# AdaLN modulation per batch row, its router logits inside the attention loop, and the first key tile's products among the mixes

**Profile.** The page is one execution under the profiler, slowest core; times in us unless marked ns, Lnnn a source line. Parts: engine busy times, 40 slices in busy tenths (PEclk is TensorE's granted clock), DMA queues, the critical chain, the costliest instruction groups (busy, mean ns, idle before and its releaser), DMA issues.

```text
span 1841.6 us, 44109 instructions
## 1 busy us (share of the span) xinstructions
PE 1587.8 (86%) x15760; PEld 1399.1 (76%) x15760; DVE 1150.8 (62%) x5104; ACT 991.9 (54%) x3427; POOL 206.6 (11%) x247
## 2 busy tenths in 40 slices
PE   6876959999976599999846579999999999999989
PEld 3443649999975599999825478888888888888888
DVE  5996441111114433233245799999999999999985
ACT  4876212332324011111044678878888888888873
POOL 0000011111115111111051000000000000000000
PEclk9997569999995699999977789999999999999999
DMA  7000165555645477777452000000000000000000
GB/s 214 24 2 1 47 225 175 179 204 173 195 143 165 171 252 255 248 250 270 171 189 89 1 2 5 5 2 5 5 5 5 5 5 5 5 5 2 5 5 10
DMA packets 91021, 171.50 MB, mean 93 GB/s; under 512 B 7989, under 2 KB 43701, under 8 KB 90422
## 3 DMA queue, kind: packets, MB, share of 16 engines
q1 hardware_dynamic: 83990, 150.07, 24.1%
q0 software_dynamic: 6816, 18.62, 3.3%
HBM read 152.15 MB, written 16.52 MB: 92 GB/s over the span
## 4 chain that ended last, share of the span: by engine, by line
PE 41%; DVE 34%; ACT 9%; issue 3%; DMA 2%; POOL 1%; DVEq 0%; ACTq 0%; POOLq 0%
PE banks L1143 12%; PE banks L891 8%; PE banks L875 7%; DVE att L1722 5%; DVE hs L1470 4%; ACT tokens L1669 4%; ACT weights L1669 4%; PE banks L1168 4%; DVE att L1716 3%; DVE hs L1465 3%; DVE weights L1731 2%; DVE weights L1511 2%; PE banks L1603 2%; PE banks L641 2%; DVE hs L1457 1%
## 5 line engine op out<-in xcount | busy, mean ns | idle before, releaser
L1603 PE MATMUL banks<-weights 128*128 128x256 f32 x1024 | 254.3, 393 | 12.0 <-DVE weights L1731 12.0
L1577 PEld LDWEIGHTS banks<-weights 128*128 128x128 f32 x2048 | 253.7, 196 | 11.5 <-issue 5.6
L1577 PE MATMUL banks<-weights 128*128 128x128 f32 x2048 | 255.4, 280 | 5.5 <-ACT weights L1588 5.5
L1631 PEld LDWEIGHTS banks<-att 128*128 128x128 bf16 x6144 | 211.8, 102 | 34.5 <-DVE att L1722 22.2
L1631 PE MATMUL banks<-att 128*128 128x32 bf16 x6144 | 217.2, 197 | 10.9 <-DVE att L1722 10.6
L1603 PEld LDWEIGHTS banks<-weights 128*128 128x128 f32 x1024 | 187.8, 193 | 34.7 <-DVE weights L1731 13.7
L1229 ACT ACTIVATE ht<-banks,bcol 128x128 f32<-128x128 f32 x156 | 44.6, 368 | 273.2 <-PE banks L1143 266.8
L943 ACT ACTIVATE ht<-banks,bcol 128x128 f32<-128x128 f32 x312 | 89.1, 369 | 185.6 <-PE banks L891 185.6
L1669 ACT ACTIVATE weights<-iotap,xg 128x128 bf16<-128x128 bf16 x512 | 152.9, 390 | 13.5 <-DVE xg L1553 13.5
L841 POOL DMA_INDIRECT xg<-rows_in,inverse x78 | 74.1, 949 | 716.7 <-DVE inverse L810 277.4
L1669 ACT ACTIVATE weights<-iotap,iotag 128x128 bf16<-128x128 bf16 x484 | 144.7, 391 | 15.3 <-DVE iotag L1553 14.8
(11 more groups left out here) (245 smaller groups left out, 2527.7 us busy)
## 6 DMA issues: line engine op xcount, KB each, us to landing
weights<-in_w1T SPq DMA_DIRECT2D x39, 1024.0 KB, 4.9
weights<-in_W SPq DMA_DIRECT2D x39, 1024.0 KB, 6.4
weights<-in_W SPq DMA_DIRECT2D x47, 512.0 KB, 3.5
rows_out<-ys SPq DMA_DIRECT2D x78, 128.0 KB, 1.7
weights<-in_w2T SPq DMA_DIRECT2D x8, 1024.0 KB, 11.3
weights<-in_downT SPq DMA_DIRECT2D x4, 1024.0 KB, 9.4
weights<-in_up SPq DMA_DIRECT2D x4, 1024.0 KB, 9.4
weights<-in_xT SPq DMA_DIRECT2D x4, 512.0 KB, 4.4
```

Source lines behind the costliest of these rows:

```text
L1577: x = e.matmul(banks[:, b, h * P:(h + 1) * P], m.downT[:, c, (CQ * q + h) * P:(CQ * q + h + 1) * P], m.xnT[:, c, i * P:(i + 1) * P], start ...
L1603: x = e.matmul(banks[:, B_OUT + i % 2, 0:D], m.hid[:, c, i % 2 * P:(i % 2 + 1) * P], m.up[:, c, :], start=(c == 0), stop=(c == NC - 1))
L1631: x = e.matmul(banks[:, B_G + n, t * NC:(t + 1) * NC], m.lo[n][:, t, :], m.hw[n][:, part].rearrange("p (g c t) -> p g c t", c=NC, t=SET)[: ...
```

**Old kernel.**

| what | value |
|---|---|
| time, median of 3 | 1844.03 us (1843.78 to 1845.3) |
| the profiled execution's own time | 1842.99 us |
| its span on the core | 1841.6 us |
| PE busy | 1587.8 us (86%) |
| DVE busy | 1150.8 us (62%) |
| ACT busy | 991.9 us (54%) |
| POOL busy | 206.6 us (11%) |
| chain that ended last | PE 41%, DVE 34%, ACT 9%, issue 3% |
| mean granted TensorE clock | 0.915 of full speed |

**Computes.**

```python
# first block
out = attention(x) @ Wo.T                                   # 16 heads of 16
rms = sqrt(mean(out * out, axis=-1) + 1e-6)
mod = silu(conditioning) @ Wc.T + bc                        # one row of 512 per batch row
shift, sc = split(mod, 2, axis=-1)
xn = out / rms * rms_scale * (1 + sc[:, None, :]) + shift[:, None, :]
logits = xn @ router_w.T                                    # 8 experts, top 2
x = x + sum_top2(softmax_top2(logits) * (gelu(xn @ w1.T + b1) @ w2.T + b2))
# second block
y = mixture_of_experts(x)                                   # top 2 of 8, three layers each
n = y * rsqrt(mean(y * y, axis=-1) + 1e-5) * norm_w
sim = (n @ wq) . keys                                       # 8 heads, 2 halves, 64 keys each
final, idx = top16(pairs(top16(sim[0]), top16(sim[1])))     # of 4096
hidden = gelu(n . expert_down[idx]) * relu(final)
x = x + hidden . expert_up[idx]
```

**Patch.** The modulation rows are made once, for the 32 batch rows, early in the attention, written to a DRAM table and read back with each row repeated for its 64 tokens. The router is folded with the output projection and the modulation scale into eight columns per batch row, so that each attention tile's logits, up to 1/rms and a shift term, come from four small matmuls in the attention loop. POOL scales and shifts tiles 0 to 13 (the first eight during attention, the others with a first scaling by ACT), DVE the last two during routing. The loads that this needs go out on ACT's queue. In the last layer, the first tile's hidden products and the second tile's similarities move in among the mixes and norms, the weights for them are loaded earlier, ACT takes part of the norm scaling, DVE makes 7 of 16 places in the first two steps, and 22 steps of the second tile's selection are put ahead of the loop.

```diff
+def loads_act(e, m, s, io):
+    for dst, src in ((m.cond1[0:COND, :], io["condT"]), (m.modw[0:COND, :], io["wcT"]), (m.modw[COND:COND + 1, :], io["bc"]),
+                     (m.rw[:, :, :], io["routerT"].rearrange("(c p) n -> p c n", p=P)),
+                     *((m.rscol[:, c:c + 1], io["rms_scale"][:, c * P:(c + 1) * P].rearrange("o p -> p o")) for c in range(KD)),
+                     (m.rsbc, io["rms_scale"].to_broadcast([BATCH, D]))):
+        e.dma_start(dst, src).then_inc(s["ld_cond"], 16)
+LD_COND = 7 * 16
+LD_SMALL = 10 * 16
...
+MOD_FIRST, MOD_POOL = 8, 14
...
+            e.wait_ge(s["rows_made"], 1)
+            e.dma_start(m.mod_table[:, 0:D], m.shift_b).then_inc(s["st_mod"], 16)
+            e.dma_start(m.mod_table[:, D:2 * D], m.scale_b).then_inc(s["st_mod"], 16)
+            e.wait_ge(s["st_mod"], 32)
+            for x in range(NT // 4):
+                for half in range(2):
+                    e.dma_start(m.weights[half * SEQ:(half + 1) * SEQ, x * REG:x * REG + 2048].rearrange("p (i n) -> p i n", i=4),
+                                m.mod_table[8 * x:8 * x + 8, :].rearrange("(o i b) n -> b o i n", o=1, b=2)[half].to_broadcast([SEQ, 4, 2 * D])
+                                ).then_inc(s["ld_mod"], 16)
...
+        for bb in range(2):
+            for c in range(KD):
+                e.matmul(banks[bb * SEQ:(bb + 1) * SEQ, B_O, D + i * NE:D + (i + 1) * NE], m.ots[:, c, bb * SEQ:(bb + 1) * SEQ],
+                         m.wo_r[:, c, 2 * i + bb, :], start=(c == 0), stop=(c == KD - 1))
...
+    def modulation():
+        e.wait_ge(s["ld_cond"], LD_COND)
+        e.wait_ge(s["silu_ready"], 1)
+        e.wait_ge(s["ones_set"], 1)
+        e.matmul(banks[0:BATCH, B_W, :], m.silu1[:, :], m.modw, start=True, stop=True)
+        for n in range(2):
+            for c in range(KD):
+                o = (n * KD + c) * BATCH
+                q = e.matmul(banks[:, B_O, o:o + BATCH], m.modw[:, n * D + c * P:n * D + (c + 1) * P], m.silu1[:, :],
+                             start=True, stop=True)
+        q.then_inc(s["mod_done"], 1)
+        e.wait_ge(s["consts"], 1)
+        for c in range(KD):
+            for a in range(KD):
+                q = e.transpose(banks[:, B_T, c * D + a * P:c * D + (a + 1) * P], m.wo[:, a, c * P:(c + 1) * P], ident[:, :])
+        q.then_inc(s["wo_turned"], 1)
+    def routers():
+        e.wait_ge(s["rows_made"], 1)
+        e.wait_ge(s["wo_copied"], 1)
+        flat = lambda a: a.rearrange("p b k -> p (b k)")
+        for a in range(KD):
+            for c in range(KD):
+                e.matmul(banks[:, B_W, a * D:(a + 1) * D], m.wo_t[:, c, a * P:(a + 1) * P], flat(m.scale_r[:, c, :, :]),
+                         start=(c == 0), stop=(c == KD - 1))
+        for half in range(2):
+            for c in range(KD):
+                q = e.matmul(banks[half * SEQ:(half + 1) * SEQ, B_O, D:D + NT * NE].rearrange("p (i k) -> p i k", k=NE),
+                             m.ones[:, 0:SEQ], m.shift_r[:, c, half::2, :], start=(c == 0), stop=(c == KD - 1))
+        q.then_inc(s["router_done"], 1)
...
+        if i == 0:
+            modulation()
     for part in range(3):
         queries_keys(1, part)
-    e.wait_ge(s["consts"], 1)
+    routers()
...
+        if i == 1:
+            e.wait_ge(s["router_copied"], 1)
...
+    def modulation():
+        by_row = lambda a: bcast(a, "p (b o) -> p b o", [P, BATCH, NE], o=1)
+        e.wait_ge(s["mod_done"], 1)
+        for c in range(KD):
+            o = (KD + c) * BATCH
+            q = e.tensor_scalar(m.scale_c[:, c, :], banks[:, B_O, o:o + BATCH], 1.0, m.rscol[:, c:c + 1], ALU.add, ALU.mult)
+        q.then_inc(*own.up())
+        e.tensor_copy(m.shift_b, banks[0:BATCH, B_W, 0:D])
+        e.scalar_tensor_tensor(m.scale_b, banks[0:BATCH, B_W, D:2 * D], 1.0, m.rsbc, ALU.add, ALU.mult)
+        router = lambda c: bcast(m.rw[:, c, :], "p (o k) -> p o k", [P, BATCH, NE], o=1)
+        for c in range(KD):
+            e.tensor_tensor(m.shift_r[:, c, :, :], by_row(banks[:, B_O, c * BATCH:(c + 1) * BATCH]), router(c), ALU.mult)
+        e.wait_ge(own.sem, own.n)
+        for c in range(KD):
+            q = e.tensor_tensor(m.scale_r[:, c, :, :], by_row(m.scale_c[:, c, :]), router(c), ALU.mult)
+        q.then_inc(s["rows_made"], 1)
...
+        if i == MOD_FIRST + 1:
+            e.wait_ge(s["squared"], MOD_FIRST)
+            scale_sums_dve(e, s, m.rms[:, 0:MOD_FIRST], m.ssq[:, 0:MOD_FIRST], 1e-6, own)
+        if i == MOD_FIRST + 2:
+            e.wait_ge(s["sqrt_done"], 1)
+            e.reciprocal(m.rms[:, 0:MOD_FIRST], m.rms[:, 0:MOD_FIRST]).then_inc(s["rms_ready"], 1)
...
+    e.wait_ge(s["ld_cond"], LD_COND)
+    e.activation(m.silu1[0:COND, :], m.cond1[0:COND, :], ACT.Silu).then_inc(s["silu_ready"], 1)
...
+    e.wait_ge(s["wo_turned"], 1)
+    e.copy(m.wo_t.rearrange("p c d -> p (c d)"), banks[:, B_T, :]).then_inc(s["wo_copied"], 1)
...
+        if i == 0:
+            e.wait_ge(s["router_done"], 1)
+            e.copy(m.shift_logit, banks[:, B_O, D:D + NT * NE])
+            e.copy(m.wo_r.rearrange("p c b k -> p (c b k)"), banks[:, B_W, :]).then_inc(s["router_copied"], 1)
...
+def modulation_pool(e, m, s, own):
+    e.wait_ge(s["ld_mod"], 8 * 16)
+    for i in range(MOD_POOL):
         if i == 0:
-            e.wait_ge(s["ld_small"], smalls)
...
+            e.wait_ge(s["rms_ready"], 1)
+        row, at = m.mod_rows[i], m.att[:, i, :]
+        if i < MOD_FIRST:
+            e.tensor_tensor(row[:, D:2 * D], row[:, D:2 * D], m.rms[:, i:i + 1].to_broadcast([P, D]), ALU.mult).then_inc(*own.up())
+            e.wait_ge(own.sem, own.n)
+        else:
+            e.wait_ge(s["att_scaled"], i - MOD_FIRST + 1)
+        e.tensor_tensor(at, at, row[:, D:2 * D], ALU.mult).then_inc(*own.up())
+        e.wait_ge(own.sem, own.n)
+        e.tensor_tensor(at, at, row[:, 0:D], ALU.add).then_inc(s["att_modulated"], 1)
+def modulate_last_dve(e, m, s, own):
+    e.wait_ge(s["ld_mod"], 8 * 16)
+    e.wait_ge(s["att_scaled"], NT - MOD_FIRST)
+    last = range(MOD_POOL, NT)
+    for i in last:
+        q = e.tensor_tensor(m.att[:, i, :], m.att[:, i, :], m.mod_rows[i][:, D:2 * D], ALU.mult)
+    q.then_inc(*own.up())
+    e.wait_ge(own.sem, own.n)
+    for i in last:
+        q = e.tensor_tensor(m.att[:, i, :], m.att[:, i, :], m.mod_rows[i][:, 0:D], ALU.add)
+    q.then_inc(s["last_modulated"], 1)
...
 def modulation_dve(e, m, s, own):
-    banks = m.banks
+    late = m.rms[:, MOD_FIRST:NT]
     e.wait_ge(s["squared"], NT)
-    scale_sums_dve(e, s, m.rms[:, :], m.ssq[:, :], 1e-6, own)
...
+    scale_sums_dve(e, s, late, m.ssq[:, MOD_FIRST:NT], 1e-6, own)
+    e.wait_ge(s["ld_small"], LD_SMALL)
+    e.wait_ge(s["sqrt_done"], 2)
+    e.reciprocal(late, late).then_inc(s["rms_ready"], 1)
+    e.wait_ge(s["rms_ready"], 2)
+    e.tensor_tensor(m.logit[:, :, :], m.banks[:, B_O, D:D + NT * NE].rearrange("p (n k) -> p n k", k=NE),
+                    bcast(m.rms[:, :], "p (n o) -> p n o", [P, NT, NE], o=1), ALU.mult).then_inc(*own.up())
+    e.wait_ge(own.sem, own.n)
+    e.tensor_tensor(m.logit[:, :, :], m.logit[:, :, :], m.shift_logit.rearrange("p (n k) -> p n k", k=NE), ALU.add
+                    ).then_inc(s["score_ready"], 1)
...
-    def widen(i):
...
+    root_act(e, s, m.rms[:, MOD_FIRST:NT], 2)
+    e.wait_ge(s["rms_ready"], 2)
+    for i in range(MOD_FIRST, NT):
+        e.activation(m.att[:, i, :], m.att[:, i, :], ACT.Copy, scale=m.rms[:, i:i + 1]).then_inc(s["att_scaled"], 1)
+    e.wait_ge(s["ld_small"], LD_SMALL)
...
+    if r == 0:
+        modulate_last_dve(e, m, s, own)
...
-FIRST_QUOTA = (30, 30, 30, 200)
+FIRST_QUOTA = (25, 25, 25, 200)
 NEXT_QUOTA = (20, 20, 3, 200)
 LATER_QUOTA = (0, 0, 0, 0, 20, 20, 20, 20)
-WEIGHTS_AT = (3, 4, 5, 6, 8, 10, 11, 12)
-NORMED = (0, 1, 4, 8, 12, 16)
-LAST_ACT = 9
+WEIGHTS_AT = (0, 1, 2, 3, 6, 7, 8, 9)
+NORMED = (0, 1, 4, 8, 14, 16)
+BY_DVE = 3
+ROOT0 = 4
+SHARED = 9
+def by_act(i, k):
+    return SHARED if i + 1 == NT or (i == 0 and k < 2) else SUB
...
-    for i in range(NT):
...
+    def turned(g):
+        for i in range(NORMED[g], NORMED[g + 1]):
+            e.wait_ge(s["scaled_n"], i + 1)
+            if i > 1:
+                e.wait_ge(s["xn_ready"], i - 1)
+            for c in range(KD):
+                q = e.transpose(banks[:, 4 + i % 2, c * P:(c + 1) * P], m.att[:, i, c * P:(c + 1) * P], m.ident[:, :])
+            q.then_inc(s["n_turned"], 1)
+    turned(0)
+    for half in range(2):
+        similar_pe(e, m, s, 0, half)
+    turned(1)
+    for q in range(2):
+        hidden_pe(e, m, s, 0, q)
+    turned(2)
+    for q in range(2, NQ):
+        hidden_pe(e, m, s, 0, q)
+    similar_pe(e, m, s, 1, 0)
+    turned(3)
+    similar_pe(e, m, s, 1, 1)
+    turned(4)
...
+    def scaled(g):
+        e.wait_ge(s["norm_ready"], g - BY_DVE + 1)
+        for i in range(NORMED[g], NORMED[g + 1]):
+            e.activation(m.att[:, i, :], m.att[:, i, :], ACT.Copy, scale=m.rms[:, i:i + 1]).then_inc(s["scaled_n"], 1)
```

(174 more changed lines are left out.)

**Predicted.** The prediction took the serial chain as the bound, at the modulation stage and the start of the key loop. From 1844 us: minus 50, plus 8 inside attention, minus 18, giving 1784 us, range 1764 to 1808.

**Effect.** New time over old: 0.9662, so faster.

The changed kernel took 1782.01 us (median of 4 runs, 1778.69 to 1783.29) beside 1843.9 us of the kernel before (median of 4, 1842.56 to 1845.3). The ratio is 0.9662, with a 95% interval from 0.9645 to 0.9678. The profiled execution took 1783.29 us, its span is 1782.0 us, and its mean granted clock 0.933.

A forecast was written before the change was run, and what follows sets the result against it.

The forecast's parts named there:

- The stage taken away, forecast 50 us: Modulation stage between attention and routing: leaves the chain, 48 us plus about 2 us for widening and table load ahead.
- The cost inside attention, forecast 8 us: Inside attention: new early operations, waits for loads, four more matmuls per tile, second root, POOL beside DVE give back 8 us.
- The key layer, forecast 18 us: Start of the key loop: earlier turn-over, about 11 us, plus similarities and shared places, some 7 us; 18 us taken.
- the turn-over of the packed keys: Start of the key loop: with hidden products among the mixes it can come about 11 us sooner, limited by DVE and ACT.
- The step from the turn-over to the places of step 2: Start of the key loop: second tile's similarities off the chain and shared places give some 7 us more.
- The other side: Attention's 16 tiles each lose 3.5 us, early loads and hidden products cost 12 us: near 1848 us; slower, chance 0.03.

**Why the prediction was right.**

The forecast was 1784 us and the time was 1782.01 us. The main cause of the gain is that the modulation stage left the chain between attention and routing: with this part of the change alone the kernel took 1804.33 us instead of 1844.73 us, 40.4 us less. The key layer's part alone gave 17.4 us (1827.36 us). Both add up to the whole to within what the runs can tell. The mechanism was forecast; that the number came within 2 us is in part luck, since errors in the terms cancel.

**The stage taken away, forecast 50 us, 49.5 us in the traces.** The prediction summed the chain's modulation matmuls, 48 us, and 2 us ahead of them, and let the 26 us from there to the first gather of the experts stand. The stretch from the copy of the last attention tile to that gather fell from 79.18 to 29.69 us. It did so by two errors that cancel. The part between that copy and the routing fell from 56.7 us to 3.5 us, 53.2 us: the 26 us had held 4.0 us of the last tile's scaling, transposes and logits, and these went too. The routing itself grew from 22.5 to 26.2 us, since DVE modulates the last two tiles in it (2.0 us) and shares the time with POOL. POOL's last operation ended at 197.4 us and the gather came at 214.12 us, so the late tiles did fit beneath the routing.

**The cost inside attention, forecast 8 us, 12.0 us between the two traces.** The profiled executions differ too much among themselves to call this term wrong. Attention ended at 172.46 us in the kernel before and at 175.61 us with the key layer's part alone, which leaves attention as it was; it ended at 184.43 us in the changed kernel, at 183.42 us with the modulation part alone and at 184.26 us with the tables' loads put back later. So these executions put the cost between 7.8 and 12.0 us. Of the 12.0 us, 1.3 us were there at the first output tile, but a kernel that only leaves out POOL's 24 operations on tiles 0 to 7, and has the same early modulation, kept that tile 0.1 us later than before (48.60 us against 48.48 us); so these 1.3 us are not shown to be the modulation's. Each of the next nine tiles took 8.88 us instead of 8.72 us, 1.5 us in all; the four extra matmuls per tile are the likely cause, not tried by themselves.

The other 9.2 us came after POOL began at 130.40 us. DVE was busy 21.51 of the 22 us from 130 to 152 us, and its multiplications with two inputs in SBUF took 1048 ns instead of 684 ns and 1511 to 1796 ns instead of 1225 ns while POOL ran. With POOL's 24 operations of this stretch left out, these durations were back at 685 and 1225 ns, and the stretch from the tenth tile to the last took 47.81 us instead of 54.72 us, 6.9 us less. With the old attention it took 45.49 us and 48.50 us in two executions. DVE's 64 instructions in it were busy 38.71 us with the POOL work and 34.05 us without, so 4.7 of the 6.9 us are DVE's own; the rest, other engines waiting in their turn among it, was not taken apart. The Trainium skill, page "SBUF — State Buffer", section "Who interferes with whom", says that a DVE instruction with two SBUF inputs contends with a GpSimd instruction that reads SBUF, and that one with at most one such input does not, outside the 2-port modes that copies and operations with a scalar can enter. The trace agrees: the addition that reads one input from PSUM stayed at 1224 ns beside POOL, and the reduction over one tensor in SBUF at 1220 ns.

The clock moves this stretch too, with POOL or without: the four matmuls of a tile's output projection took 2.02 us at the end of the changed kernel's attention, at a granted clock of 0.50 (1.2 GHz), 2.00 us at the same level in the kernel without the POOL work, and 1.07 us there one tile later at full clock.

**The key layer, forecast 18 us, 17.4 us alone, and 18.3 us between the traces.** The total was right and its split was not. Counted from the second mixture's last store, the turn-over of the packed keys came 6.1 us sooner (3.3 us with the key layer's part alone) and not 11 us, because the hidden products did not leave the chain: they moved to the middle of the mixes and still hold it for 10.7 us there (ACT waits for them before it squares the next tile and takes the next root). The second tile's similarities, which stood behind the turn-over before, now stand ahead of it on the chain for 3.4 us more. With the dense tables' loads put back later the kernel took 1789.28 us, 7.3 us more, and a load of 8.29 us stood on the chain before the hidden products; so the earlier loads are needed. The step from the turn-over to the places of step 2 then gave 9.0 us where 7 us were forecast, from two similarity stages taken out from between ACT's places and 14 of 48 places moved to DVE. It took 22.50 us in both kernels without the key layer's part and 13.48 us with it, alone or in the changed kernel. The loop behind it was another 3.2 us shorter: 814.6 and 814.9 us with this part, 818.1 and 819.4 us without. What each of the part's own pieces gave was not tried. The prediction also called the row at 1023.51 us DVE's first weighing. It is the comparison for the places of step 2, and the first weighing stood at 1020.31 us; the sum doesn't change by it.

**The middle.** From the first gather to the last store of the second mixture the changed kernel was 3.7 us shorter, though nothing was changed there, and nothing in the prediction stood for it. The same stretch took 674.03 us before, 674.63 us with the key layer's part alone, 672.85 us with the modulation part alone, 672.64 us without POOL's 24 operations, 670.93 us with the later loads and 670.29 us in the changed kernel. All six kernels are alike there, and the stretch still differs by up to 4.3 us among them. That it makes up for most of what attention cost beyond 8 us in this pair of traces is luck.

**The other side.** The forecast's way to slower needed 3.5 us lost in each of 16 tiles and 12 us beside. Its sum is also off: 1844 - 50 - 18 + 56 + 12 is 1844 us, or 1852 us if the 8 us stay in, not 1848 us. The most that one tile lost beside POOL was 2.5 us, the five behind it lost 0.9 to 1.8 us each, and the nine ahead of it 0.16 us each.

**What to carry to other kernels.**

When a serial stage hands each tile round three engines, its worth on the chain is its full length, and it can be summed from the chain before anything is built; what it costs to spread that work over a full stage elsewhere is the term that needs the margin. Before work is given to an idle POOL, look at the inputs of what DVE runs at that time: here operations on two tensors in SBUF paid, and small copies and scalar operations within SBUF too, while one with an input in PSUM and a reduction did not. Before a few us of one stage are explained, compare that stage in runs that leave it alone: here it moved by 3 us without any change. When products are moved ahead of the place where they are waited for, check that the engines between do not wait for them in their new place.

**What the runs showed of the hardware that had not been expected.**

POOL and DVE slow each other down, in both directions; the forecast named POOL beside DVE as one of several costs and gave it no size of its own. In the changed kernel's timeline POOL's multiplications and additions of 128x256 f32 take 0.72 us where they are not held up and up to 1.59 us beside DVE's operations on two tensors in SBUF (start us, us, engine, line, operation, tiles):

```profile
131.09 0.72 POOL L752 TENSOR_TENSOR att<-att,weights 128x256 f32<-128x256 f32 x1
...
133.26 1.13 POOL L752 TENSOR_TENSOR att<-att,weights 128x256 f32<-128x256 f32 x1
...
139.94 1.59 POOL L754 TENSOR_TENSOR att<-att,weights 128x256 f32<-128x256 f32 x1
```

Small operations pay the most in proportion. Beside POOL in the routing, the addition of the two one-hot tensors (`both`) took 0.69 us and copies of 8 to 32 elements per partition 0.57 to 0.59 us; in the kernel before, with POOL idle, they took 0.29 and 0.17 to 0.18 us. Before:

```profile
233.10 0.29 DVE L743 TENSOR_TENSOR both<-onehot 128x128 f32<-128x128 f32 x1
233.42 0.17 DVE L748 COPY before<-both 128x8 f32<-128x8 f32 x1
```

The changed kernel:

```profile
191.92 0.69 DVE L818 TENSOR_TENSOR both<-onehot 128x128 f32<-128x128 f32 x1
192.65 0.57 DVE L823 COPY before<-both 128x8 f32<-128x8 f32 x1
...
193.44 0.59 DVE L823 COPY sums<-before 128x16 f32<-128x16 f32 x1
...
194.24 0.58 DVE L823 COPY before<-sums 128x32 f32<-128x32 f32 x1
```
